# Post-norm attention and ternary feed-forward: all steps and banks reordered, the batch loop written out, products of ones in eleven gaps

### Which function is being tuned?

```python
# x: (8, 512, 256); 16 heads of 16; expert width 1024
def attention(x, Wqkv, bqkv, Wo, bo):
    q, k, v = heads(split(x @ Wqkv + bqkv, 3))
    scores = einsum('bhid,bhjd->bhij', q, k) * scale + alibi_causal_bias
    out = einsum('bhij,bhjd->bhid', softmax(scores), v)
    return merge_heads(out) @ Wo + bo
def ffn(x, W_up, W_gate, W_down):
    wu, wg, wd = ternary_quant(W_up), ternary_quant(W_gate), ternary_quant(W_down)
    return (silu(x @ wu.T) * (x @ wg.T)) @ wd.T
x = layernorm(x + attention(x, ...))
x = layernorm(x + ffn(x, ...))
```

### What was edited?

The lists of all six stages are written anew, with other banks for most steps. LOOP is executed by a loop of the program that writes the kernel, so its five iterations are written out as instructions with constant semaphore counts; SECOND and LOOP remain one list. A new step `fill.n.b` lets TensorE multiply the 128 by 128 tile of ones by itself n times into bank b, with no reader: 30 and 22 times in PRE, 3, 2, 9 and 2 in FIRST, 2 in SECOND and in each LOOP iteration, 3 and 3 in SEVENTH, 16 in LAST. In PRE, the steps `load_wo` and `bias_fold` move from the head of the list towards its middle and its end.

```diff
--- before.py
+++ after.py
@@ -121,109 +121,112 @@
 
 
 PRE_ORDER = """
-    load_wo bias_fold@7 xsq load_consts.0 ssum@5 raise scale tx.0@3 tx.1@7 w_cast.0 w_cast.1 qk.1@7 part_write.1.1
-    part_write.1.0 qk.0@0 part_write.0.0 part_write.0.1 load_consts.1 stack_read.0
+    xsq raise load_consts.0 ssum@7 part_write.1.0 scale tx.0@3 load_wo part_write.1.1 part_write.0.0 part_write.0.1 tx.1@5
+    w_cast.0 fill.30.4 qk.1@4 qk.0@6 load_consts.1 stack_read.0 fill.22.0 bias_fold@0 w_cast.1
 """
 
 FIRST_ORDER = """
...
+    v_out.2 load_weights.2.1 take.1.7 max.0.5@0 fill.3.1 max.0.1@1 abs_sum.2 take.0.3 v.3@3 max.0.3@5 take.0.8 take.1.5
...
+    load_weights.1.0 max.0.2@3 fill.2.7 ssum@7 load_weights.0.1 part_write.3.0 max.0.0@5 max.1.8@2 part_write.2.0
...
+    part_write.3.1 stack_read.1 mt_out.0 fill.9.0 mt.0@0 max.1.4@7 take.1.4 fill.2.0 max.1.6@0 take.1.8 v_out.3 scale
...
 SECOND_ORDER = """
...
+    ffn_stats.1 pv.1.2 nt.0@6 part_write.1.1 exp.2.4@5 pv.1.3 exp.2.9@4 part_write.0.1 ln2 fill.2.3 exp.3.6@3 exp.3.3@2
...
 LOOP_ORDER = """
-    max.0.7@2 v.0@5 v.1@4 v_out.0 take.0.7 ln1 v_out.1 max.0.5@5 take.0.5 max.1.9@6 take.1.9 qk.3@7 v.2@5 load_res max.0.6@4
-    take.0.6 max.1.6@7 v_out.2 max.0.9@5 take.0.9 x1t.0@0 x1_lo.0 x1t.1@1 x1_lo.1 take.1.6 part_write.3.1 qk.2@2 max.1.2@4
-    max.0.3@0 max.0.0@3 max.0.4@6 max.0.1@5 take.0.1 up.0@1 up.1@2 gate.0@7 load_next take.1.2 take.0.3 take.0.0 gate.1@3
...
+    v_out.0 take.1.0 take.1.9 v.0@7 ln1 qk.3@0 take.1.2 max.1.9@4 take.0.0 max.0.0@1 max.1.0@7 max.0.9@6 x1_lo.0 qk.2@5
+    part_write.3.0 v_out.1 v.1@7 x1_lo.1 take.0.9 take.1.6 take.0.3 v_out.2 max.1.2@4 v.2@0 x1t.0@2 x1t.1@5 max.0.6@0
+    take.0.2 max.1.6@4 max.0.3@2 swish.0 max.0.2@7 up.0@3 up.1@6 swish.1 v.3@5 take.0.6 gate.0@1 v_out.3 load_res swiglu.0
...
+    ffn_stats.1 pv.1.2 nt.0@6 part_write.1.1 exp.2.4@5 pv.1.3 exp.2.9@4 part_write.0.1 ln2 fill.2.3 exp.3.6@3 exp.3.3@2
...
 SEVENTH_ORDER = """
...
+    v_out.2 v.2@5 x1t.0@4 fill.3.0 x1t.1@0 max.0.2@1 max.0.7@2 x1_lo.0 part_write.3.0 fill.3.6 max.0.1@6 take.0.8 max.1.4@0
...
 LAST_ORDER = """
...
+    fill.16.7 x1t.0@7 x1t.1@5 ln1.0 up.0.0@3 up.1.0@7 gate.0.0@2 gate.1.0@5 gate.2.0@0 ln1.1 hidden_hi.0.0 up.2.0@2 x1_lo.0
...
@@ -440,8 +443,16 @@
 
             def fills(self, step):
                 n = self.use[step]
-                return n if self.name != "LOOP" else self.it * FILLS["LOOP"][self.number[step]] + (
-                    n - FROM["LOOP"] * FILLS["LOOP"][self.number[step]])
+                return n if self.name != "LOOP" else n + (self.it - FROM["LOOP"]) * FILLS["LOOP"][self.number[step]]
+
+            def wait_free_for_fill(self, eng, position, n):
+
+
+                before = FILLS_BEFORE[self.name][n] + sum(self.number.get(s) == n for s in STEPS[self.name][:position])
+                if self.name == "LOOP":
+                    before += (self.it - FROM["LOOP"]) * FILLS["LOOP"][n]
+                if not (isinstance(before, int) and before == 0):
+                    eng.wait_ge(bank_drained[n], before)
 
             def wait_free(self, eng, step):
                 n = self.fills(step)
@@ -472,7 +483,7 @@
 
             for name in ("PRE", "FIRST", "SECOND"):
                 body(name, FROM[name])
-            with eng.Fori(FROM["LOOP"], FROM["SEVENTH"]) as it:
+            for it in range(FROM["LOOP"], FROM["SEVENTH"]):
                 body("LOOP", it)
             for name in ("SEVENTH", "LAST"):
                 body(name, FROM[name])
@@ -605,13 +616,18 @@
         def _(pe):
             def body(name, it):
                 rg = Banks(name, it)
-                for step in STEPS[name]:
+                for position, step in enumerate(STEPS[name]):
                     kind, b = step[0], it + iteration_offset(step)
                     first = isinstance(b, int) and b == 0
                     if step in rg.number:
                         rg.wait_free(pe, step)
                         bank = rg.bank(step)
-                    if kind == "tx":
+                    if kind == "fill":
+                        _, products, n = step
+                        rg.wait_free_for_fill(pe, position, n)
+                        for _ in range(products):
+                            pe.matmul(banks[n][:, 0:P], ones[:, :], ones[:, :], start=True, stop=True)
+                    elif kind == "tx":
                         f = step[1]
                         if f == 0:
                             at_least(pe, x_in, 16, b, 16)
```

More of the change, by code:

```diff
@@ L130 @@
[L130 to L144, removed]
@@ L145 @@
-    wo.0.0@3 wo.1.0@7 nt_out.3 at.1@2 wo.0.1 stack_read.0 wo.1.1 ternary.2.2
+    load_weights.1.1 load_next qk.2@6 qk.3@3 take.0.7 v_out.0 take.0.9 v.0@2 v_out.1 v.1@2 max.0.7@5 max.1.2@6 take.0.6
+    max.0.6@7 max.0.9@4 take.1.0 max.1.0@1 v.2@0 max.0.4@5 take.1.1 take.0.4 max.1.1@2 load_weights.2.0 take.0.5 take.0.1
+    v_out.2 load_weights.2.1 take.1.7 max.0.5@0 fill.3.1 max.0.1@1 abs_sum.2 take.0.3 v.3@3 max.0.3@5 take.0.8 take.1.5
+    take.0.0 load_weights.0.0 take.0.2 load_res max.1.7@7 max.1.5@0 raise max.0.8@4 take.1.2 part_write.2.1 xsq
@@ new lines @@
+    load_weights.1.0 max.0.2@3 fill.2.7 ssum@7 load_weights.0.1 part_write.3.0 max.0.0@5 max.1.8@2 part_write.2.0
+    part_write.3.1 stack_read.1 mt_out.0 fill.9.0 mt.0@0 max.1.4@7 take.1.4 fill.2.0 max.1.6@0 take.1.8 v_out.3 scale
+    abs_sum.0 abs_sum.1 take.1.3 max.3.2@3 take.1.9 max.1.9@5 take.1.6 max.1.3@4 wsum@7 mt_out.1 take.3.2 mt.1@0 take.2.7
+    take.3.9 ternary.2.0 max.2.7@5 max.2.8@7 exp.0.0@4 exp.0.3@2 max.3.9@6 exp.0.9@0 exp.0.6@1 take.2.8 take.3.3 max.2.6@2
+    max.3.3@5 take.2.6 tx.0@0 max.2.4@4 take.2.4 exp.0.1@1 max.2.0@6 take.2.3 tx.1@7 max.2.3@3 take.2.0 exp.0.5@1 exp.1.2@5
@@ new lines @@
+    exp.1.5@2 take.2.9 take.2.2 take.2.5 take.2.1 exp.1.6@4 max.2.9@5 take.3.1 exp.1.0@1 exp.0.2@2 mt_out.2 max.2.5@4
+    exp.0.8@0 max.2.2@3 exp.1.9@1 part_write.0.0 take.3.7 exp.0.7@6 max.3.1@7 max.2.1@5 exp.1.4@2 exp.0.4@0 qk.1@3 mt.2@1
+    exp.1.8@5 max.3.7@6 max.3.0@2 qk.0@4 take.3.0 max.3.5@6 take.3.5 part_write.1.1 max.3.6@3 max.3.8@0 exp.1.7@7 max.3.4@1
+    exp.1.3@2 pv.0.0@5 pv.0.1 exp.1.1@6 pv.0.2 pv.0.3 mt.3@4 exp.2.1@0 exp.2.8@1 exp.2.0@7 exp.2.9@3 pv.1.0@2 pv.1.1
+    exp.2.3@1 exp.2.5@6 exp.2.4@7 exp.2.2@4 pv.1.2 exp.2.7@3 nt.0@0 pv.1.3 exp.2.6@1 exp.3.8@0 take.3.4 take.3.8
@@ L146 @@
+    part_write.1.0 take.3.6 exp.3.6@7 part_write.0.1 nt.1@2 mt_out.3 ternary.0 exp.3.9@4 exp.3.1@6 exp.3.0@5 exp.3.7@0
+    nt_out.0 stack_read.0 ternary.1 exp.3.3@3 pv.2.0@7 pv.2.1 nt_out.1 pv.2.2 exp.3.2@2 exp.3.5@0 exp.3.4@5 ternary.2.1
+    pv.2.3 at.0@4 pv.3.0@3 nt_out.2 pv.3.1 pv.3.2 pv.3.3 ternary.2.2 nt.2@2 nt.3@0 wo.0.0@5 at.1@3 nt_out.3 wo.1.0@6 wo.0.1
+    wo.1.1
 """
 SECOND_ORDER = """
-    max.0.7@2 v.0@5 v.1@4 v_out.0 take.0.7 ln1 v_out.1 max.0.5@5 take.0.5 max.1.9@6 take.1.9 qk.3@7 v.2@5 load_res max.0.6@4
@@ L150 @@
-    take.0.6 max.1.6@7 v_out.2 max.0.9@5 take.0.9 x1t.0@0 x1_lo.0 x1t.1@1 x1_lo.1 take.1.6 part_write.3.1 qk.2@2 max.1.2@4
-    max.0.3@0 max.0.0@3 max.0.4@6 max.0.1@5 take.0.1 up.0@1 up.1@2 gate.0@7 load_next take.1.2 take.0.3 take.0.0 gate.1@3
-    take.0.4 swish.0 up.2@0 part_write.3.0 swish.1 max.1.4@2 up.3@5 swiglu.0 hidden_hi.0 max.0.2@4 swiglu.1 hidden_hi.1
-    gate.2@1 take.1.4 max.1.3@7 swish.2 part_write.2.0 max.1.0@2 gate.3@0 swish.3 swiglu.2 hidden_hi.2 take.1.0 swiglu.3
-    v.3@3 v_out.3 part_write.2.1 take.0.2 up.4@5 max.1.8@6 take.1.8 max.1.5@0 hidden_hi.3 max.0.8@3 xsq take.0.8 up.5@4
@@ new lines @@
+    part_write.3.0 v_out.1 v.1@7 x1_lo.1 take.0.9 take.1.6 take.0.3 v_out.2 max.1.2@4 v.2@0 x1t.0@2 x1t.1@5 max.0.6@0
+    take.0.2 max.1.6@4 max.0.3@2 swish.0 max.0.2@7 up.0@3 up.1@6 swish.1 v.3@5 take.0.6 gate.0@1 v_out.3 load_res swiglu.0
+    max.0.7@2 max.0.8@7 xsq take.0.7 up.2@3 hidden_hi.0 max.0.5@4 gate.1@5 take.0.8 swish.2 swiglu.1 swiglu.2 take.0.5
+    gate.2@6 swish.3 up.3@0 part_write.2.1 up.4@1 hidden_hi.1 take.1.4 max.0.1@5 hidden_hi.2 swish.4 hidden_hi.3 take.0.1
+    part_write.2.0 max.1.4@2 gate.3@7 gate.4@4 max.0.4@6 max.2.9@3 max.1.3@1 max.1.8@0 down.0.0@2 down.0.1 gate.5@5 up.5@6
@@ new lines @@
+    swiglu.3 up.6@4 mt.0@7 take.0.4 swiglu.4 load_next gate.6@1 take.1.3 take.1.8 part_write.3.1 max.1.7@3 hidden_hi.4
+    max.1.5@0 take.2.9 max.1.1@6 hidden_hi.5 swish.5 down.0.2 stack_read.1 swish.6 up.7@4 mt_out.0 ssum@7 down.1.0@3
+    take.1.7 down.0.3 swiglu.5 gate.7@5 take.1.5 take.1.1 down.1.1 mt.1@0 down.0.4 swish.7 raise max.2.5@6 max.2.8@1
+    max.2.7@4 swiglu.6 down.1.2 down.0.5 hidden_hi.6 mt_out.1 hidden_hi.7 exp.0.5@7 exp.0.0@0 max.3.2@5 swiglu.7 down.1.3
+    down.0.6 take.2.7 exp.0.2@4 max.2.6@6 exp.0.7@7 take.2.5 take.2.8 take.3.2 down.0.7 take.2.6 ffn_sum.0 scale max.2.1@1
@@ new lines @@
+    exp.0.8@4 take.2.1 take.2.3 take.2.0 exp.0.1@5 take.2.4 take.2.2 take.3.4 exp.0.6@0 down.1.4 max.2.0@4 exp.1.7@6
```

(34 more changed lines are left out.)

44 lines of the change are left out of this document (27 added, 17 removed).

### What does the profiler show before the change?

One profiled execution on the slowest core, in us unless ns is written; L12 is line 12 of the kernel. 1 busy time (PEld: TensorE's weight loads), 2 busy tenths in 40 slices (PEclk: granted clock), 3 DMA queues, 4 the chain that ended last, 5 costly groups with the idle time before them and its releaser, 6 DMA issues.

```text
span 774.0 us, 14483 instructions
## 1 busy us (share of the span) xinstructions
PE 602.4 (78%) x4040; PEld 299.4 (39%) x4040; DVE 483.6 (62%) x1630; ACT 398.4 (51%) x677; POOL 309.9 (40%) x532
## 2 busy tenths in 40 slices
...
GB/s 115 109 250 28 17 69 96 42 1 44 103 105 2 2 112 97 41 1 54 132 63 1 0 111 89 49 1 1 145 103 1 0 94 59 70 1 2 6 23 28
DMA packets 36422, 43.91 MB, mean 57 GB/s; under 512 B 5509, under 2 KB 32510, under 8 KB 36362
## 3 DMA queue, kind: packets, MB, share of 16 engines
...
## 4 chain that ended last, share of the span: by engine, by line
PE 44%; DVE 14%; ACT 14%; issue 14%; SPq 5%; DMA 4%; POOL 2%; DVEq 1%; ACTq 0%; POOLq 0%
PE bank L731 11%; ACT probs L815 10%; PE bank L743 8%; PE bank L657 6%; PE bank L673 4%; DVE bank L948 4%; PE bank L684 3%; SPq L590 3%; PE bank L636 3%; DMA q_stack<-max_parts 3%; DVE neg_max L948 2%; PE bank L645 2%; PE bank L717 2%; DVE x L868 2%; PE bank L708 2%
## 5 line engine op out<-in xcount | busy, mean ns | idle before, releaser
L948 DVE CUSTOM_DVE_ANT_0 bank<-bank,causal_wide 128x256 f32<-128x256 f32 (+3 forms) x512 | 236.5, 521 | 89.4 <-PE bank L657 75.2
L815 ACT ACTIVATE probs<-bank,exp_scale 128x512 f32<-128x512 f32 x320 | 196.7, 730 | 90.1 <-PE bank L673 89.7
L1079 POOL TENSOR_SCALAR_AFFINE_SELECT probs<-probs 128x256 f32<-128x256 f32 (+1 forms) x320 | 121.1, 383 | 134.5 <-ACT probs L815 132.7
L657 PE MATMUL bank<-k_stack,q_stack 62*128 62x512 f16 (+3 forms) x512 | 107.4, 343 | 52.0 <-DVE neg_max L948 21.2
L1128 POOL TENSOR_TENSOR hidden_lo<-hidden,hidden_hi 128x512 f16<-128x512 f32 (+1 forms) x72 | 75.0, 1048 | 129.4 <-ACT hidden_hi L846 128.3
L673 PE MATMUL bank<-q_stack,k_stack 64*128 64x384 f16 (+3 forms) x512 | 91.8, 322 | 29.4 <-DMA q_stack<-max_parts 19.0
L684 PE MATMUL bank<-probs,v_ones 128*32 128x512 f32 (+3 forms) x1024 | 86.1, 449 | 7.0 <-POOL probs L1079 6.2
L657 PEld LDWEIGHTS bank<-k_stack,q_stack 62*128 62x128 f16 x512 | 33.4, 101 | 118.3 <-issue 36.4
L948 DVE DVE_READ_ACCUMULATOR2_ANT neg_max<- 128x1 f32 x512 | 72.2, 141 | 0.0
L846 ACT ACTIVATE hidden_hi<-hidden 128x512 f16<-128x512 f32 (+1 forms) x72 | 40.7, 577 | 58.2 <-DVE hidden L1018 58.2
L743 PE MATMUL bank<-tern_down,hidden_hi 128*128 128x256 f16 x256 | 67.5, 295 | 3.0 <-DVE neg_max L948 2.3
...
## 6 DMA issues: line engine op xcount, KB each, us to landing
...
q_stack<-max_parts SPq DMA_DIRECT2D x128, 2.0 KB
```

The lines of the kernel that those rows point to most:

```text
L657: mm = pe.matmul(bank[:, col:col + P * (tile + 1)], q_stack[rows, 2 * g + i, P * tile:P * (tile + 1)], k_stack[rows, 2 * g + i, 0:P * (til ...
L815: rg.drained(act.activation(probs[:, g % 2, n, :], rg.bank(step)[:, :], ACT.Exp, scale=exp_scale[:, 0:1]), step)
L948: taken = dve.tensor_tensor_reduce(scores, scores, causal_wide[:, SEQ - width:SEQ], -1.0, LOWEST_START, ALU.add, ALU.min, neg_max[:, g, at ...
L1079: return pool.affine_select(out=v, in_=v, compare_op=ALU.is_ge, fill=0.0, base=0, pattern=([[0, blocks]] if blocks > 1 else []) + [[1, P]] ...
```

### What were the times without the change?

| | |
|---|---|
| time before, median of 3 runs | 775.92 us (774.67 to 778.14) |
| the profiled execution's own time | 775.82 us |
| its span in the trace | 774.0 us |
| mean granted TensorE clock | 0.894 of full speed |
| TensorE matmul busy | 602.4 us (78%) |
| VectorE busy | 483.6 us (62%) |
| ScalarE busy | 398.4 us (51%) |
| GpSimd busy | 309.9 us (40%) |
| chain that ended last, by engine | PE 44%, DVE 14%, ACT 14%, issue 14%, SPq 5%, DMA 4% |

### Faster or slower?

Change in run time: -18.2%.

The changed kernel takes 634.29 us (median of 4 runs, 633.78 to 637.12) against 775.57 us before (4 runs beside it): a ratio of 0.8183 with a 95% interval of 0.8156 to 0.821, 141 us less. The profiled execution took 637.12 us with a span of 635.4 us. The forecast of 740 us had the direction; the time lies 87 us under the low end of its range.

The account below looks back on a forecast made before the run. The prediction took TensorE as the busiest engine but not always the limit, with 72.75 to 73.82 us of work in periods of 88.27 to 90.27 us. It summed 775.9 - 23.8 - 7 - 5 = 740 us, between 721 and 756 us.

Parts of the forecast that it names:

- The jump: LOOP's four periods with a jump back: writing the loop out removes the stall there and takes off 23.8 us.
- Order and banks in the periods: TensorE's 11.6 us idle time in a period without the jump: about 1 us recovered in each of seven, 7 us.
- The start: Before the periods: products of ones, weights loaded in another order and the output bias folded later give 5 us.
- The rival, a slower order: New order starves TensorE by some 4.5 us in each of seven periods, 31.5 us, giving 784 us; slower: chance 0.05.

### Why was the prediction wrong?

**The cause of the 141 us.** About 10 us are the jump of the loop; the other 130 us came with the new lists (764 us with only the loop written out, 634 us with the change). The kernel was not at the limit of any engine: in each period TensorE stood still for 12 to 16 us, while the engines that read its eight banks stood still waiting for TensorE: VectorE 75 us over the whole execution for the scores that it takes maxima of, ScalarE 90 us for those of the exponentials (17 us each after the change). The new lists, order and banks together, remove most of both: a period of the written-out loop went from 85.3 to 69.4 us (70.6 us in every second one), with TensorE's idle time down from 12.6 us to 2.5 us and its own work down from 72.8 to 66.9 us, while the granted clock rose from 0.94 to 1.00. Neither half does it alone. Varied in the repeated stages, with the loop written out: the new order with banks in plain rotation gave periods of 85 to 89 us (742 us in all), no better than the old lists; the old order with banks chosen to be free in time 78.5 us (730 us); the new order with banks chosen by that same rule 71.9 us (646 us); the new order with its own banks 69.4 to 70.6 us (634 us). The periods are what compares here, as the kernels with the new order have the new lists in the other stages too.

**The jump (23.8 us forecast): the right mechanism, its size wrong.** I saw a stall at the loop's jump back, and took for its price the difference between four periods with a jump and the one period without. With the loop written out and nothing else changed the kernel got only 8 to 9 us faster (ratio 0.9895, 0.9843 to 0.9946), and with the loop put back under the new lists it got 9.9 us slower. The unexplained wait of VectorE in the trace, 3.0 to 3.4 us at each of the four jumps, had shown the size at once. The single period of 83.09 us that I measured against was short without having to do with the jump: with no loop at all the first period is 83.35 us and the four behind it are 85.1 to 85.8 us.

**Order and banks in the periods (7 us forecast): the step that failed.** I read 11.6 us of TensorE idle time in a period without a jump, and forecast 1 us of it back in each of seven periods, without asking what ended that idle time; the rest stood in my sum as if it were work. The runs showed some 10 us of idle time back in a period, and with TensorE's shorter work 15 to 16 us: 85.3 us with only the loop written out, 69.4 to 70.6 us with the new lists. The waits would have said it. TensorE's largest ones in that period of 85.3 us, with the old lists (us in total, times, longest):

```profile
PE bank L657 <- DMA k_stack<-qk_slots: 3.2, 1, 3.2
PE bank L657 <- DVE hidden L1018: 2.4, 2, 2.2
PE bank L731 <- DVE neg_max L948: 1.8, 3, 0.7
PE bank L657 <- DVE neg_max L948: 1.8, 2, 1.0
```

The last three, 6.0 of 12.6 us, are TensorE in front of a bank that VectorE has yet to read; the first is the DMA of the keys. One example: the old list gives bank 7 to `gate.6` and next to `max.2.4`; by the semaphore events of the same period, the gate was filled at 316.2 us, VectorE had read it at 330.5 us, and TensorE stood 2.2 us in front of `max.2.4`, with all later scores behind it. Such a wait binds both sides: VectorE gets no maxima while TensorE waits for VectorE. The Trainium skill, page "PSUM — Partial Sum Buffer", section "Engine vs sequencer instructions", says that the queues of ScalarE, VectorE and GpSimd are strictly first in, first out and that matmuls start and complete in program order; the trace agrees, as every TensorE step behind `max.2.4` in the list filled its bank only after that 2.2 us wait. Idle time that comes from a bad place in a queue, and not from work, can be won back by another order with banks that fit it, and most of it was.

What the order does beside the banks shows in the run with the old order and free banks: its largest waits were 36.6 us for the maxima on their way through DMA and 22.0 us for the keys. In the changed kernel these two are 1.2 and 7.1 us. In the LOOP list 18, 21, 19 and 10 steps of TensorE (products of ones not counted) stand between the transpose of a group's maxima and the first exponential that needs them, against 12, 20, 14 and 8 before. That these particular distances make the difference was not tried on its own.

**The clock, which had no term in the sum.** I counted 72 to 73 us of TensorE work a period as fixed. It is not; it went down with the idle time. In the traces, a period with 12.6 us of TensorE idle time ran at a granted clock of 0.94 with 72.8 us of work, one with 13.8 us at 0.90 with 74.4 us, and one with 2.5 us at 1.00 with 66.9 us; 0.94 is a mean of stretches at the two levels of 1.2 and 2.4 GHz: in that first period the granted clock was 0.50 from 334 to 336 us and 1.00 from 337 to 341 us. Idle time does not fix the clock by itself: another period with 13.5 us of it ran at 0.94 with 71.5 us of work. Of the 15.9 us that a period became shorter, 10.0 us are idle time and 5.9 us are TensorE's own work, done at the higher clock. No run changed the clock of a period alone, so how much of the 5.9 us is the clock's is not shown. The Trainium skill, page "TensorE: Matmul & The Clock Gate", section "A second HAM failure mode: psum-queue depth-cycling", describes TensorE idling briefly between groups of matmuls as it goes through PSUM banks, and its clock then moving between the two levels; the trace agrees: both levels stand in the period with 12.6 us of idle time (0.94 on average), the higher one alone in the period with 2.5 us (1.00).

**The start (5 us forecast): the right direction, by luck.** I expected products of ones that hold the clock, another order of the weights' loads and a later folding of the output bias to give 5 us. The second iteration's first bank was filled 8.9 us earlier (109.8 us against 118.6 us). The products have no part in it: without any of them it was filled at 108.8 us and the kernel took 635.6 us, the same within the intervals. They do raise the clock there, from 0.62 to 0.74 between 40 and 80 us, but the chain that ended last consists of DMAs and their issues from 25.3 to 61.7 us. Nor does the later folding of the bias show much: without the products, TensorE began the first projection at 21.3 us, against 21.8 us before. The time from FIRST's first bank to SECOND's fell by 15.4 us, while the part ahead of it grew by 6.6 us; FIRST has a new order and new banks as well, and what they bring there, or what the order of the loads brings, was not tried on its own.

**The rival, a slower order.** I named an order that starves TensorE as the strongest way to a slower time. That danger was real, though it came from the banks: with the new order and banks in plain rotation the six repeated iterations took 527.7 us, against 509.0 us with the old lists written out, some 3 us more in each where I had feared 4.5 us. That this kernel, at 742 us, was still faster than before comes from the other stages and from the jump.

What stays open: how far the old order could come with banks found in several rounds, since its rule used the times of one run, and so the exact split between order and banks; and how much of the 24 us and 5 us gained in SEVENTH and LAST, and of the 15 us in FIRST, belongs to which, since only the repeated stages were varied.
